# A two-layer kernel with its last loop period written out, six more filler calls, a bias over 128 rows and new instruction lists

**Trace summary.** How to read it: one execution, slowest core, us unless ns; L and a number is a source line. 1 busy time by engine, 2 the same in 40 slices (tenths; PEclk the granted TensorE clock), 3 DMA queues, 4 the chain that set the end, 5 groups by cost and what they waited for, 6 DMA issues and landing times.

```text
span 347.9 us, 8664 instructions; the slowest of 8 cores (345.8 to 347.9 us)
## 1 busy us (share of the span) xinstructions
PE 329.2 (95%) x3109; PEld 267.2 (77%) x3109; DVE 283.4 (81%) x522; ACT 267.4 (77%) x603; POOL 274.4 (79%) x299
## 2 busy tenths in 40 slices
PE   7797789999999899998999999999999999999996
PEld 7666468988778467877767878788788788788765
DVE  2889797788997899999898898788879779789613
ACT  1769875789174769999979889988878878878820
POOL 4236489879989957899999999999879788789740
PEclk9989899999999999999999999999999999999999
DMA  6999501131611547997603499290090180180001
GB/s 155 265 206 278 139 8 33 33 62 30 92 33 36 113 95 168 263 246 111 122 20 67 92 263 244 53 253 19 12 254 10 27 246 3 40 237 0 2 2 60
DMA packets 65845, 38.21 MB, mean 110 GB/s; under 512 B 40860, under 2 KB 65239, under 8 KB 65547
## 3 DMA queue, kind: packets, MB, share of 16 engines
q1 hardware_dynamic: 65785, 37.65, 46.2%
q10 hardware_dynamic: 18, 0.00, 0.0%
HBM read 26.53 MB, written 0.52 MB: 78 GB/s over the span
## 4 chain that ended last, share of the span: by engine, by line
PE 63%; POOL 11%; issue 10%; DVE 9%; ACT 4%; DMA 2%; SPq 1%; DVEq 0%; POOLq 0%; ACTq 0%
PE log_ps L1223 22%; PE slot_ps L1240 8%; PE out_ps L1271 5%; POOL r_gate L535 5%; PE misc_ps L1257 3%; PE slot_ps L1183 3%; PE misc_ps L1187 3%; PE slot_ps L1187 3%; PE misc_ps L1183 3%; POOL r_ctx L543 3%; PE out_ps L1120 2%; DMA r_x<-in_x 2%; POOL r_diff L549 2%; PE log_ps L1103 2%; PE log_ps L1165 2%
## 5 line engine op out<-in xcount | busy, mean ns | idle before, releaser
L1223 PE MATMUL log_ps<-r_phi,r_x 128*128 128x256 f16 x1152 | 133.9, 273 | 2.4 <-DVE r_at L984 2.0
L1223 PEld LDWEIGHTS log_ps<-r_phi,r_x 128*128 128x128 f16 x1152 | 112.0, 98 | 18.2 <-issue 4.9
L535 POOL TENSOR_TENSOR r_gate<-r_at 128x512 f32<-128x512 f32 x64 | 81.9, 1283 | 10.4 <-ACT r_at L717 10.1
L968 DVE TENSOR_REDUCE r_attn<-log_ps 128x256 f32<-128x768 f32 x64 | 61.0, 953 | 14.3 <-PE log_ps L1223 13.7
L984 DVE SCALAR_TENSOR_TENSOR r_at<-r_attn,log_ps 128x768 f32<-128x768 f32 x64 | 60.8, 951 | 1.6
L543 POOL TENSOR_TENSOR r_ctx<-r_gate 128x256 f32<-128x256 f32 x64 | 50.8, 798 | 6.0 <-DVE r_ctx L976 4.7
L717 ACT ACTIVATE r_at<-r_at 128x768 f32<-128x768 f32 x64 | 53.0, 830 | 1.0
L549 POOL TENSOR_TENSOR r_diff<-r_cut,r_diff 128x256 f16<-128x256 f32 x64 | 47.7, 752 | 6.6 <-ACT r_diff L739 6.5
L1240 PE MATMUL slot_ps<-r_diff,r_own 128*128 128x256 f16 x384 | 49.6, 273 | 0.5 <-POOL r_diff L549 0.5
L976 DVE SCALAR_TENSOR_TENSOR r_ctx<-r_at,r_ctx 128x256 f32<-128x256 f32 x64 | 42.1, 665 | 6.8 <-ACT r_ctx L731 6.2
L1240 PEld LDWEIGHTS slot_ps<-r_diff,r_own 128*128 128x128 f16 x384 | 37.1, 98 | 7.3 <-POOL r_diff L549 2.0
(11 more groups left out here) (147 smaller groups left out, 590.9 us busy)
## 6 DMA issues: line engine op xcount, KB each, us to landing
r_w<-in_L_ffn_W SPq DMA_DIRECT2D x8, 2048.0 KB, 11.3
r_x<-in_x SPq DMA_DIRECT2D x7, 512.0 KB, 13.5
r_own<-in_L_ffn_phi SPq DMA_DIRECT2D x1, 2048.0 KB, 10.1
r_diff<-in_L_ffn_b SPq DMA_DIRECT2D x32, 64.0 KB, 7.8
r_w<-in_L_xattn_W_qv SPq DMA_DIRECT2D x1, 1024.0 KB, 9.9
r_x<-in_x SPq DMA_DIRECT2D x4, 128.0 KB, 3.0
out<-r_x SPq DMA_DIRECT2D x4, 128.0 KB, 1.8
r_w<-in_ctx SPq DMA_DIRECT2D x1, 308.0 KB
```

What stands on the lines that cost most here:

```text
L535: pool.tensor_tensor(pair_sum[:, s % 2], e[:, 0:2], e[:, 2:4], ALU.add).then_inc(pair_ready, 1)
L968: dve.tensor_reduce(top[:, s % 2], diffs_ps[s % 2].rearrange("p b n -> p n b"), AX.X, ALU.max).then_inc(diff_top, 1)
L1223: last = pe.matmul(diffs_ps[s % 2][:, b - 1], dxt[:, g, xs, t, h], phh[:, ws, h, c * CW:c * CW + CW], start=(n == 0 and h == 0), stop=(n = ...
```

**Timings so far.**

| | before |
|---|---|
| median of 3 timed runs | 352.6 us (351.85 to 352.84) |
| time of the profiled execution | 349.84 us |
| span of its slowest core | 347.9 us |
| TensorE matmul (PE) busy | 329.2 us, 95% |
| TensorE weight load (PEld) busy | 267.2 us, 77% |
| VectorE (DVE) busy | 283.4 us, 81% |
| ScalarE (ACT) busy | 267.4 us, 77% |
| GpSimd (POOL) busy | 274.4 us, 79% |
| mean granted TensorE clock, by core | 0.985 to 1.000 |

**Computes.**

```python
def xattn(encoder_hc, decoder_hq, w_sim, b_sim, W_qv, b_qv):
    w1, w2, w3 = w_sim[:d], w_sim[d:2*d], w_sim[2*d:]
    Sim = (encoder_hc @ w1)[:, :, None] + (decoder_hq @ w2)[:, None, :] \
        + einsum('bid,bjd->bij', encoder_hc * w3, decoder_hq) + b_sim[0]
    hq_hat = einsum('bij,bjd->bid', softmax(Sim, axis=2), decoder_hq)
    Batt = softmax(max(Sim, axis=2), axis=1)
    hc_bar = einsum('bi,bid->bd', Batt, encoder_hc)[:, None, :]
    feats = concatenate([encoder_hc, hq_hat, encoder_hc * hq_hat, encoder_hc * hc_bar], -1)
    return feats @ W_qv + b_qv

def ffn(x, phi, W, b):                                   # N, P = 64, 32
    logits = einsum('bmd,dnp->bmnp', x, phi)
    dispatch = softmax(logits, axis=0)                   # over the four batches
    combine = softmax(logits.reshape(bsz, m, n * p), -1).reshape(bsz, m, n, p)
    slots = einsum('bmd,bmnp->bnpd', x, dispatch)
    y = einsum('bnpd,nde->bnpe', slots, W) + b[None, :, None, :]
    return einsum('bnpd,bmnp->bmd', y, combine)

x = x + xattn(layernorm(x), ctx, ...)
x = x + ffn(layernorm(x), ...)
```

**Change tried.** The bias row of the context values was one row of `r_diff`, multiplied by one row of ones. Now GpSimd clears 128 rows of the same place, the bias is loaded into the first of them behind that, and the matmul takes all 128 rows with 128 rows of ones. The loop over periods ends one period earlier, and the calls of turns 56 to 63 are written out in each engine's list with the closing calls; TensorE's output mixes of turns 56 to 60 stand there behind the last differences. The filler calls 16 to 21 are new. The lists of all engines for the first layer and for turns 0 to 31 are in a new order. The lists of the diff are cut here: of the head the first lines of ScalarE, VectorE and TensorE are shown, and of the end the whole.

```diff
         wsim_rows = r_cut[0:3 * H, 0:P]
+        bqv_rows = r_diff[:, 0:D]
         bqv_row = r_diff[0:1, 0:D]
...
+        bqv_zero = sem("bqv_zero")
...
             pool.tensor_copy(ident_half, ident[:, :]).then_inc(ident_set, 1)
+            pool.memset(bqv_rows, 0.0).then_inc(bqv_zero, 1)
             pool.memset(part, 1.0 / S).then_inc(part_set, 1)
...
+            for turn in range(WOVEN, STEPS - MT, MT):
...
+            sums(56); weights_low(56); totals(56); sums(57); totals(57); sums(58); weights_low(57); totals(58)
+            sums(59); totals(59); sums(60); totals(60); sums(61); weights_low(58); weights_low(59); weights_low(60)
+            sums(62); totals(61); totals(62); sums(63); weights_low(61); totals(63); weights_low(62); weights_low(63)
             weights_low(64); weights_low(65)
...
             act.dma_start(bsim[0:2], b_sim.partition_broadcast(2)).then_inc(small_in, 16)
+            act.wait_ge(bqv_zero, 1)
             act.dma_start(bqv_row, b_qv.rearrange("(a d) -> a d", a=1)).then_inc(small_in, 16)
...
-            context_copy(); hq_high(); norm_x(0); x_high(0, 1); x_high(0, 0); norm_x(1); attn_exp(0); x_high(1, 1)
-            x_high(1, 0); attn_high(0); norm_x(2); norm_x(3); x_high(2, 1); w3_high(); x_high(2, 0); attn_exp(1)
-            context_high(); row_exp(0); attn_high(1); x_high(3, 1); norm_x(4); x_high(3, 0); attn_exp(2); norm_x(5)
-            attn_high(2); gated_high(0); x_high(4, 1); wx_high(0); phi_high(0); x_high(5, 1); phi_high(1); x_high(4, 0)
-            attn_exp(3); row_exp(1); attn_high(3); phi_high(2); gated_high(1); norm_x(6); attn_exp(4); wx_high(1)
-            gated_high(2); x_high(5, 0); attn_high(4); norm_x(7); attn_exp(5); phi_high(3); attn_high(5); x_high(6, 0)
...
+            hq_high(); norm_x(0); context_copy(); x_high(0, 0); x_high(0, 1); norm_x(1); x_high(1, 1); x_high(1, 0)
+            attn_exp(0); attn_high(0); norm_x(2); context_high(); x_high(2, 1); x_high(2, 0); norm_x(3); attn_exp(1)
+            w3_high(); x_high(3, 1); x_high(3, 0); row_exp(0); attn_high(1); norm_x(4); attn_exp(2); wx_high(0)
+            gated_high(0); attn_high(2); phi_high(0); x_high(4, 1); phi_high(1); attn_exp(3); x_high(4, 0); norm_x(5)
+            attn_high(3); gated_high(1); row_exp(1); x_high(5, 0); x_high(5, 1); phi_high(2); phi_high(3); norm_x(6)
+            attn_exp(4); gated_high(2); wx_high(1); attn_high(4); x_high(6, 0); x_high(6, 1); norm_x(7); attn_exp(5)
...
-            logs(64); weights(64); weights(65); weights_high(64); weights_high(65); slots_copy(68); y_high(70)
+            caps(56); weights(56); logs(56); exps(56); weights_high(56); caps(57); exps(57); weights(57); caps(58)
+            logs(57); exps(58); caps(59); weights_high(57); exps(59); weights(58); weights_high(58); logs(58); logs(59)
+            caps(60); exps(60); weights(59); logs(60); caps(61); weights_high(59); exps(61); weights(60)
+            slots_copy(60); weights_high(60); logs(61); caps(62); exps(62); caps(63); exps(63); weights(61)
+            weights(62); weights_high(61); logs(62); y_high(62); weights_high(62); logs(63); weights(63); logs(64)
+            weights(64); weights_high(63); weights_high(64); weights(65); weights_high(65); slots_copy(68); y_high(70)
...
-            stats_x(0); wsim_copy(); stats_x(1); context_row(); sim_weights(); x_low(0, 1); x_low(0, 0); context_low()
-            sim_most(0); stats_x(2); attn_divide(0); stats_x(3); attn_low(0); x_low(1, 1); x_low(1, 0); stats_x(4)
-            stats_x(5); sim_most(1); batch_top_local(0); x_low(2, 1); x_low(2, 0); row_cut(0); attn_divide(1)
-            values_low(); attn_low(1); stats_x(6); sim_most(2); row_copy(0); x_low(3, 1); gate(0, 0); bar(0); w3_low()
-            attn_divide(2); gate(0, 1); x_low(3, 0); gate_weights(0); attn_low(2); x_low(4, 1); sim_most(3)
-            batch_top_local(1); wx_low(0); stats_x(7); row_cut(1); gate(1, 1); attn_divide(3); add_x1(0, 0); gate(1, 0)
-            x_low(4, 0); attn_low(3); row_copy(1); add_x1(0, 1); stats_x1(0); sim_most(4); bar(1); gate_weights(1)
...
+            stats_x(0); wsim_copy(); context_low(); stats_x(1); x_low(0, 0); x_low(0, 1); context_row(); sim_weights()
+            stats_x(2); sim_most(0); x_low(1, 1); x_low(1, 0); attn_divide(0); stats_x(3); attn_low(0); stats_x(4)
+            values_low(); x_low(2, 0); sim_most(1); x_low(2, 1); batch_top_local(0); stats_x(5); row_cut(0)
+            attn_divide(1); stats_x(6); attn_low(1); w3_low(); row_copy(0); x_low(3, 1); sim_most(2); bar(0)
+            gate(0, 0); gate_weights(0); gate(0, 1); attn_divide(2); wx_low(0); x_low(3, 0); attn_low(2); sim_most(3)
+            stats_x(7); batch_top_local(1); x_low(4, 1); gate(1, 0); attn_divide(3); row_cut(1); gate(1, 1)
+            attn_low(3); x_low(4, 0); row_copy(1); add_x1(0, 1); x_low(5, 0); bar(1); sim_most(4); x_low(5, 1)
+            gate(2, 0); add_x1(0, 0); gate(2, 1); gate_weights(1); attn_divide(4); stats_x1(0); attn_low(4); wx_low(1)
...
-            log_sums(64); log_sums(65); y_bias(70); y_low(71)
+            most(56); log_sums(56); cuts(56); most(57); cuts(57); log_sums(57); most(58); cuts(58); most(59); cuts(59)
+            log_sums(58); most(60); cuts(60); log_sums(59); most(61); cuts(61); log_sums(60); log_sums(61); most(62)
+            cuts(62); most(63); cuts(63); log_sums(62); y_bias(62); log_sums(63); log_sums(64); y_low(63); log_sums(65)
+            y_bias(70); y_low(71)
...
-                    pe.matmul(hw_ps[b], ones[0:1, 0:J], bqv_row, start=False, stop=True).then_inc(hw_done, 1)
+                    pe.matmul(hw_ps[b], ones[:, 0:J], bqv_rows, start=False, stop=True).then_inc(hw_done, 1)
...
-            warm(0); warm(1); turn_wsim(); warm(2); warm(3); warm(4); warm(5); warm(6); turn_context(); warm(7)
-            warm(8); context_row(); warm(9); warm(10); warm(11); warm(12); turn_x(0, 0); turn_x(0, 1); warm(13)
-            warm(14); similarity(0); turn_x(1, 0); turn_x(1, 1); values(); turn_x(2, 0); turn_x(2, 1); similarity(1)
-            warm(15); spread_top(0); turn_x(3, 1); hat(0, 0); turn_x(3, 0); similarity(2); batch_row(0); hat(0, 1)
-            turn_row(0); turn_x(4, 1); hat(1, 0); hat(1, 1); turn_x(4, 0); similarity(3); turn_x(5, 1); spread_top(1)
-            mix(0, 0); batch_row(1); mix(0, 1); similarity(4); hat(2, 1); turn_row(1); hat(2, 0); turn_x(5, 0)
-            mix(1, 1); hat(3, 1); mix(1, 0); turn_x(6, 1); similarity(5); hat(3, 0); turn_x(6, 0); mix(2, 1)
-            spread_top(2); mix(2, 0); batch_row(2); similarity(6); turn_x(7, 1); hat(4, 0); turn_row(2); hat(4, 1)
-            turn_x(7, 0); mix(3, 1); mix(3, 0); hat(5, 0); hat(5, 1); similarity(7); mix(4, 1); spread_top(3)
-            mix(4, 0); batch_row(3); hat(6, 0); hat(6, 1); turn_row(3); mix(5, 0); hat(7, 1); mix(5, 1); hat(7, 0)
...
+            warm(0); warm(1); warm(2); turn_wsim(); warm(3); warm(4); warm(5); warm(6); warm(7); warm(8); warm(9)
+            warm(10); warm(11); warm(16); turn_context(); turn_x(0, 0); turn_x(0, 1); context_row(); warm(17); warm(18)
+            warm(12); turn_x(1, 0); turn_x(1, 1); similarity(0); values(); turn_x(2, 1); turn_x(2, 0); similarity(1)
+            warm(13); turn_x(3, 0); spread_top(0); turn_x(3, 1); warm(19); hat(0, 0); batch_row(0); warm(20)
+            similarity(2); turn_row(0); warm(14); turn_x(4, 1); warm(15); hat(0, 1); hat(1, 1); warm(21); hat(1, 0)
+            turn_x(4, 0); similarity(3); mix(0, 0); spread_top(1); mix(0, 1); turn_x(5, 0); turn_x(5, 1); batch_row(1)
+            similarity(4); hat(2, 1); turn_row(1); hat(2, 0); mix(1, 1); turn_x(6, 0); turn_x(6, 1); hat(3, 1)
+            hat(3, 0); mix(1, 0); similarity(5); mix(2, 1); turn_x(7, 0); spread_top(2); mix(2, 0); batch_row(2)
+            hat(4, 1); hat(4, 0); turn_x(7, 1); turn_row(2); similarity(6); mix(3, 1); hat(5, 0); hat(5, 1); mix(3, 0)
+            similarity(7); mix(4, 1); hat(6, 1); spread_top(3); hat(6, 0); mix(4, 0); batch_row(3); mix(5, 1)
+            turn_row(3); mix(5, 0); own_logits(0, 0); own_logits(0, 1); hat(7, 1); hat(7, 0); mix(6, 0); mix(6, 1)
+            mix(7, 0); mix(7, 1); own_logits(0, 2); own_logits(0, 3); own_logits(1, 0); own_logits(1, 1)
...
-            mix_outs(64); mix_outs(65); mix_outs(66); mix_outs(68); mix_outs(72); slots_of(64); slots_of(65)
-            slots_of(66); mix_outs(73); slots_of(67); slots_of(68); mix_outs(74); mix_outs(76); experts_of(69)
-            mix_outs(80); mix_outs(81); mix_outs(82); mix_outs(84); mix_outs(88); mix_outs(89); mix_outs(90)
-            mix_outs(92)
+            differences_of(56); differences_of(57); slots_of(56); differences_of(58); slots_of(57); differences_of(59)
+            differences_of(60); slots_of(58); differences_of(61); slots_of(59); slots_of(60); differences_of(62)
+            differences_of(63); experts_of(61); slots_of(61); slots_of(62); mix_outs(56); mix_outs(57); mix_outs(58)
```

(104 more changed lines are left out.)

76 lines of the change are left out of this document (11 added, 65 removed).

**Outcome.** Change in run time: -1.0%.

Four runs of the changed kernel took 348.05 us at the median (347.23 to 349.23), beside 352.23 us for the kernel before. The ratio is 0.9898 with a 95% interval of 0.9863 to 0.9933: the change saves 1.0%, some 3.6 us (2.4 to 4.8 us); the two medians lie 4.2 us apart. The forecast was 350.5 us.

What follows compares the result with a forecast made beforehand. TensorE was taken as the bound, so only its idle time, low clock or added work moves the end: 352.6 - 1.2 + 0.9 - 1.5 - 0.3 = 350.5 us, with a range of 347.0 to 354.5.

Steps and rivals of the forecast that it cites:

- TensorE sets the pace from 240 to 280 us: From 240 to 280 us TensorE is busy for all 40.00 us at full clock; no other compute engine passes 34.01.
- The head: Early stretch holding most removable time: 1.2 us of clock, part of 1.5 us of idle time, less 0.9 us for fillers.
- the fall of the clock at 40 us: From 40 to 44 us the granted clock is 0.63; the new fillers were expected to hold it, worth 1.2 us.
- The fillers: 48 more matmuls in the gaps from 28 to 40 us: 3.9 us, about 3 in idle time, 0.9 in the path.
- The bias over 128 rows: Bias matmuls cost nothing extra, 405 ns also at 128 rows, and may help hold the clock around the first dip.
- The smaller gaps between 100 and 160 us: TensorE idle time there; with the head's 2.91 + 0.55 us, reordering the lists should win back about 1.5 us.
- The last period: End of the kernel: 4 output products behind the last differences; TensorE waits only 0.49 us, so 0.3 us at most.

Runs made afterwards that it cites:

- one mixed kernel: The kernel before with the changed kernel's lists up to the first difference of turn 0, joined as the kernel before joins them: 351.35 us, ratio 1.0001.

**Why the direction was right, the size too small and the place half right.**

**Main cause.** The kernel became faster in three places. The new order of turns 0 to 31, with the calls around turn 0, takes 1.6 us out of that stretch (101.0 to 99.4 us), and the written-out last period 0.8 us out of the rest (118.7 to 117.9 us; with that period alone back in the loop 118.8 us, and the kernel took 348.75 us). Both are the same on every core. The new first layer, with its fillers, lets the latest core start turn 0 some 1.4 us earlier (at 126.6 us in 33 executions of the kernel before, at 125.15 us in four of the changed one, an estimate from the spans of the cores). Together that is 3.8 us, beside the 3.6 us of the ratio and the 4.2 us between the medians. With the kernel before's whole first layer, its fillers and its one-row bias, put back, the kernel took 348.55 us, ratio 0.9905 to the kernel before; the whole change gave 348.05 us and 0.9898. With the new first layer alone, joined to turn 0 as before, it took 351.35 us, ratio 1.0001: its latest core started turn 0 about 1 us earlier, and turns 0 to 31 took 101.5 to 102.4 us and not 101.0.

**TensorE sets the pace from 240 to 280 us: right.** It was busy for all 40 us in both kernels. How full it is can be read from 36 difference matmuls of 256 columns in a row, which took 4.09 us with 273 ns for one: (4090 - 273) / 35 = 109 ns from start to start. The Trainium skill, on its page "TensorE: Matmul & The Clock Gate", section "Back-to-back issue gap", gives columns / 2.4 + 2.5 ns as the gap of a single isolated matmul at the full clock, 109 ns for 256 columns, and 131 ns for 512 columns in a stream with weight loads, where the formula has 216 ns. The trace has a stream with weight loads and agrees with the formula: 109 ns for 256 columns, and for six matmuls of 512 columns in 1.46 us, with 379 ns for one, (1460 - 379) / 5 = 216 ns; the measurement decides. In such a run there is no slack between the matmuls, only gaps in front of groups.

**The head would give 1.2 us of clock and a part of 1.5 us of idle time, less 0.9 us for the fillers: about right in size, but the fall of the clock at 40 us was not held on the late cores.** The spans give 1.4 us on the latest core and 1.9 us on the mean core, and the mean granted clock rose from 0.992 to 0.997. Over a span of 348 us that is worth 1.5 us at the most, as TensorE is not busy in all of it (an estimate). How this divides between clock and waits was not measured. The two traces alone would mislead. On their latest cores turn 0 starts at 124.7 us before and 125.2 us after, on cores whose clock stayed full at 123.5 and 123.8 us before and at 120.6 to 120.9 us after. The four cores of the changed kernel that end last are those whose clock still falls at 39 to 41 us. There TensorE waited for transfers in place of VectorE. The chain that ended last on the latest core, and the waits of its TensorE from 4 to 50 us:

```profile
4.17 14.48 DMA r_x<-in_x
...
34.21 6.44 DMA r_at<-r_cut
```

```profile
PE log_ps L1118 <- ACT r_xn L593: 4.8, 4, 1.7
PE log_ps L1180 <- DMA r_at<-r_cut: 2.9, 1, 2.9
```

The input of the third group of rows landed 14.48 us after its issue and held up VectorE's statistics, and the turned attention weights took 6.44 us. Over the cores the wait for these weights goes with the fall of the clock: 2.1 to 3.1 us on the four with a fall at 39 to 41 us, 1.0 to 1.2 us on the three without any (core 2, with 2.3 us, has its fall at 18 us). From 36 to 48 us TensorE was busy for 9.07 us at a granted clock of 0.86 on the latest core, and for 10.69 us at 1.00 on core 0. The dip followed the wait: with TensorE starved for 2.24 us of 36 to 40 us, the fillers in between did not hold the clock. What delays the transfer on some cores and not on others was not tried. The forecast read one core of one execution, where the end of a kernel on eight cores is that of the latest one.

**The fillers would hold the clock and cost 0.9 us net of idle time: right in kind.** They took 3.5 us of TensorE. Without them the changed kernel took 349.3 us, 1.25 us more, with 11 falls of the clock ahead of 45 us over the cores and not 5. About 0.8 us of that loss lies in turns 0 to 31 (100.1 to 100.3 us, not 99.3 to 99.5), where ScalarE waited 2.8 to 3.0 us on every core for a transfer of turned rows during turns 0 to 2, and 1.5 us for GpSimd with the fillers. What they cost by themselves was not measured.

**The bias over 128 rows would cost nothing: right.** Its matmuls took 379 ns, the old ones 405 ns, and with one row the changed kernel took 348.0 us. It also gives nothing.

**The smaller gaps between 100 and 160 us shared in 1.5 us: under-sized, and sought in too short a stretch.** Turns 0 to 31 alone gave 1.6 us, of which 1.24 us are idle time of TensorE (2.83 to 1.59 us), and over half of that lay behind 160 us. These are the waits of TensorE from 160 us to turn 32 on the slowest core, before and then after:

```profile
169.46 4.09 PE L1223 MATMUL log_ps<-r_phi,r_x 128*128 128x256 f16 x36 [0.61 <-DVE r_at L984]
200.45 1.93 PE L1257 MATMUL misc_ps<-r_w,r_own 128*32 128x256 f32 x32 [0.38 <-ACT r_own L746]
215.92 2.12 PE L1223 MATMUL log_ps<-r_phi,r_x 128*128 128x256 f16 x18 [0.33 <-DVE r_at L984]
```

```profile
168.44 2.13 PE L1238 MATMUL log_ps<-r_phi,r_x 128*128 128x256 f16 x18 [0.39 <-DVE r_at L996]
185.26 4.09 PE L1238 MATMUL log_ps<-r_phi,r_x 128*128 128x256 f16 x36 [0.16 <-DVE r_at L996]
```

They fall from 1.32 to 0.55 us. A likely reason, not tried by itself, is where the own logits of the last two row tiles stand. They had in part run as a pair or, between turns 17 and 18, as four, with 9.1 us from the start of the one's differences to the start of the other's; in the new order they stand one at a time, and it is at most 5.2 us around one. That the calls around turn 0 are part of the gain was shown: with the old first layer and `own_low(0)`, `x1_high(7)` and `xn2_low(1)` left at their old places turns 0 to 31 took 100.9 us and the kernel 351.45 us, and with them and the transfers of the own weights moved 99.3 us and 348.55 us.

**The last period could give 0.3 us at the most: under-sized.** It gave 0.8 us. The idle time of 0.49 us was read as the bound, but the time that counts as busy fell by 0.3 us as well (118.21 to 117.90 us for the same matmuls): what is busy is not all work, and idle time alone does not bound a new order's gain. Which calls give these tenths was not isolated.

**What stays open.** The 1.4 us of the first layer rest on spans and on a maximum over eight cores that scatters by 2 to 4 us from execution to execution. Put back alone, the old first layer cost only 0.5 us over four executions each (348.55 and 348.05 us), because its latest core then started turn 0 at 125.85 us and not at the 126.6 us of the 33. Why the new first layer with the old turns makes turns 0 to 31 longer is not known.

**What to carry to other kernels.**

Cut a kernel of woven lists at a point that all engines pass, and compare the time on either side on every core: what repeats on all cores to 0.2 us is the order's own doing (one mixed kernel alone spread by 0.9 us there), and the rest is scatter that one profile can't forecast. The constant part then turns the spans of executions without a trace into a measurement of the part that scatters. Lists are only as good as their joins: three calls and a few transfers at the seam between two stages decided 1.6 us (100.9 or 99.3 us for the same 32 turns), all that the new order of these turns gave, so a part must be tried with its seam. Before a gain in a first stage that waits for memory is counted or written off, look at the latest core over many executions: one pair of traces showed no gain there, the spans of 33 and 4 executions 1.4 us.

**What had not been expected.**

- Two sound orders, joined badly, gave a kernel slower than both: the new first layer with the old turns was 0.6% slower than the kernel before (turns 0 to 31 in 104.3 us), through five waits of TensorE for VectorE that sum to 5.2 us.
- Taking 48 filler matmuls out ahead of 45 us made a stretch that begins 80 us later 0.8 us longer, with ScalarE waiting there for a transfer and not for GpSimd.
